# A graph layer on one core: another order of the operations in a pipelined turn, a moved branch target and narrower pick bands

## What was changed

It does four things. The lists of steps on TensorE, VectorE and ScalarE are put in another order, with some lags changed: the edge picks move from the head of TensorE's turn (lag 2) to a place between the turned maxima and update 1 (lag 1), update 2 goes behind the picks of the nodes' maxima, and the final normalisation runs a turn later. VectorE's branch tests the opposite condition, so that the windowed program stands directly behind it. The look-up of the nodes' start rows and the list of end nodes move from VectorE's and GpSimd's set-up into turns 2 to 6 of the loop's unrolled head. The bands of tiles 1 and 2 of the edge picks go from 328 and 356 columns to 284 and 308, with the checks that go with them (the last chunk is left out where its columns are padding).

```diff
-    BANDS = ((0, 0, 284), (3, 284, CH), (1, 28, 356), (2, 156, CH), (4, 412, CH))
+    BANDS = ((0, 0, 284), (3, 284, CH), (1, 60, 344), (2, 180, 488), (4, 412, CH))
...
-    AT_LEAST = ((284, P), (356, 2 * P))
-    BELOW = ((27, P), (155, 2 * P), (283, 3 * P), (411, 4 * P), (CH - 1, WIN))
+    AT_LEAST = ((284, P), (344, 2 * P), (488, 3 * P))
+    BELOW = ((59, P), (179, 2 * P), (283, 3 * P), (411, 4 * P), (CH - 1, WIN))
...
+        def choose_ahead(eng, general, windowed):
+
+            eng.wait_ge(s_misfit, 1)
+            with eng.If(eng.value_load(any_misfit[0:1, 0:1], min_val=0, max_val=1) < 1):
+                windowed()
+            with eng.Else():
+                general()
+            eng.end_ifs()
...
             def windowed():
-                pool.wait_ge(s_found_idx, 1)
-                pool.wait_ge(s_dst_rows, 16)
-                pool.indirect_dma_start(out=found[:, :], ...
+                def find_nodes():
+                    pool.wait_ge(s_found_idx, 1)
+                    pool.wait_ge(s_dst_rows, 16)
+                    pool.indirect_dma_start(out=found[:, :], ...
...
+                    if t == SLOTS + 1:
+                        find_nodes()
...
-                pipeline(act, [(9, update_hidden), (10, deviation), (2, dst_columns), (3, messages), (10, normalise_first), (8, agg_columns),
-                               (7, split_ewindow), (2, hidden), (1, src_columns), (3, message_rows), (10, normalise_last), (0, split_window),
-                               (3, store)], at={})
+                pipeline(act, [(11, deviation), (3, messages), (7, split_ewindow), (8, agg_columns), (11, normalise_first), (11, normalise_last),
+                               (2, hidden), (1, src_columns), (3, message_rows), (0, split_window), (3, store), (1, dst_columns),
+                               (8, update_hidden)], at={})
...
-            (the look-up of the start rows and the list of end nodes, in VectorE's set-up)
+                def find_rows():
+                    dve.wait_ge(s_last_T, 1)
+                    own(dve.tensor_copy(last_row[:, :], small_ps[0:NC, 0:NC]))
...
+                def find_ends():
+                    dve.wait_ge(s_end_lists, 16 * 2)
+                    own(dve.tensor_tensor(same_c[:, :, :], dst_c[:, :, :], next_c[:, :, :], ALU.is_equal))
...
-                pipeline(dve, [(10, moments), (1, pick_columns), (10, factors), (1, window_rest), (10, shifts), (9, residual), (3, node_column),
-                               (7, end_nodes), (3, run_maximum), (7, pick_ends), (2, hidden_rest), (1, src_rest), (9, statistics)],
-                         at={3: find_starts, 5: keep_starts})
+                pipeline(dve, [(1, pick_columns), (11, factors), (1, window_rest), (11, shifts), (3, run_maximum), (7, end_nodes), (9, residual),
+                               (3, node_column), (7, pick_ends), (2, hidden_rest), (1, src_rest), (10, statistics), (10, moments)],
+                         at={2: find_rows, 3: find_ends, 5: find_starts, 6: keep_starts})
...
-            choose(dve, general, windowed)
+            choose_ahead(dve, general, windowed)
...
-                pipeline(pe, [(2, pick_rows), (9, update_2), (3, layer_2), (8, pick_ends), (2, layer_1), (1, turn_rows), (3, turn_maxima),
-                              (9, turn_sums), (8, update_1)], at={4: turn_starts})
+                pipeline(pe, [(3, layer_2), (8, pick_ends), (9, update_2), (2, layer_1), (1, turn_rows), (3, turn_maxima), (1, pick_rows),
+                              (8, update_1), (9, turn_sums)], at={5: turn_starts})
```

More of the change, by code:

```diff
@@ L47, in gnn_layer @@
     GRID = CH // Q
-    AT_LEAST = ((284, P), (356, 2 * P))
-    BELOW = ((27, P), (155, 2 * P), (283, 3 * P), (411, 4 * P), (CH - 1, WIN))
+    AT_LEAST = ((284, P), (344, 2 * P), (488, 3 * P))
+    BELOW = ((59, P), (179, 2 * P), (283, 3 * P), (411, 4 * P), (CH - 1, WIN))
     STEP_AT_LEAST = (56, 156, 264, 372, CH)
     STEP_AT_MOST = (264, 364)
-    CHECKS = CH + 7 * GRID + 8
+    CHECKS = CH + 7 * GRID + 9
     AHEAD = 2
@@ L291, in windowed @@
             def windowed():
-                pool.wait_ge(s_found_idx, 1)
-                pool.wait_ge(s_dst_rows, 16)
-                pool.indirect_dma_start(out=found[:, :], out_offset=None, in_=dst_rows[:, :],
-                                        in_offset=bass.IndirectOffsetOnAxis(ap=row_i[:, 0:1].bitcast(U32), axis=0)).then_inc(s_found, 16)
+                def find_nodes():
+                    pool.wait_ge(s_found_idx, 1)
+                    pool.wait_ge(s_dst_rows, 16)
+                    pool.indirect_dma_start(out=found[:, :], out_offset=None, in_=dst_rows[:, :],
+                                            in_offset=bass.IndirectOffsetOnAxis(ap=row_i[:, 0:1].bitcast(U32), axis=0)).then_inc(s_found, 16)
                 def ewindow_rest(c, slot):
@@ L621, in _ @@
             dve.memset(w12[:, :, :], 1.0).then_inc(s_w_ones, 1)
+            dve.memset(flags[:, CH + 7 * GRID:CHECKS], 0.0)
             dve.memset(max_rows[:, :, :, 0:D], 0.0)
@@ L641, in _ @@
             for n, (j, limit) in enumerate(AT_LEAST + BELOW):
-                last = dve.tensor_scalar(flags[:, at + n:at + n + 1], dst_f[:, j:j + 1], dst_f[:, 0:1], float(limit), ALU.subtract,
+                full = NC if j < TAIL or n >= len(AT_LEAST) else NC - 1
+                last = dve.tensor_scalar(flags[0:full, at + n:at + n + 1], dst_f[0:full, j:j + 1], dst_f[0:full, 0:1], float(limit), ALU.subtract,
                                          ALU.is_lt if n < len(AT_LEAST) else ALU.is_ge)
@@ L654, in _ @@
             split(lambda k: row_part[:, k, :], row_f2[:, 0, :], row_f2[:, 1, :]).then_inc(s_split, 1)
[L655 to L665, removed]
             dve.wait_ge(s_weights, 16 * 10)
@@ L719, in node_column @@
                     dve.tensor_copy(max_rows[:, slot % 2, :, D], end_node[:, bass.ds(c, 1), :].rearrange("p a q -> p (a q)")).then_inc(s_column, 1)
+                def find_rows():
+                    dve.wait_ge(s_last_T, 1)
+                    own(dve.tensor_copy(last_row[:, :], small_ps[0:NC, 0:NC]))
+                    own(dve.tensor_scalar(below[:, 0:NC], last_row[:, :], bound[:, 0:1], None, ALU.is_lt))
+                    own(dve.tensor_reduce(row_count[:, :], below[:, 0:NC], AX.X, ALU.add))
+                    own(dve.tensor_scalar(row_f[:, :], row_count[:, :], float(NC - 1), None, ALU.min))
+                    dve.tensor_copy(row_i[:, :], row_f[:, :]).then_inc(s_found_idx, 1)
+                def find_ends():
+                    dve.wait_ge(s_end_lists, 16 * 2)
+                    own(dve.tensor_tensor(same_c[:, :, :], dst_c[:, :, :], next_c[:, :, :], ALU.is_equal))
+                    own(dve.scalar_tensor_tensor(out=end_node[:, :, :], in0=same_c[:, :, :], scalar=NONE, in1=dst_c[:, :, :],
+                                             op0=ALU.mult, op1=ALU.add))
                 def find_starts():
```

## The computation

```python
def layer(h, w, src, dst, W1, b1, W2, b2, U1, c1, U2, c2):
    msg_in = concatenate([h[src], h[dst], w[:, None]], axis=1)
    msg = relu(msg_in @ W1 + b1) @ W2 + b2
    agg = segment_max(msg, dst, num_segments=n)
    agg = where((deg > 0)[:, None], agg, 0)
    upd_in = concatenate([h, agg], axis=1)
    return relu(upd_in @ U1 + c1) @ U2 + c2

x = layernorm(x + layer(x, edge_weight, src, dst, ...))
```

## Where the time went without the edit

| | before |
|---|---|
| time, median of 3 runs | 947.09 us (946.45 to 949.12) |
| the profiled execution's own time / its span | 946.96 / 945.1 us |
| TensorE busy | 893.5 us (95%) |
| VectorE busy | 831.5 us (88%) |
| ScalarE busy | 770.6 us (82%) |
| GpSimd busy | 558.6 us (59%) |
| from 300 to 600 us: TensorE, VectorE, ScalarE, GpSimd busy | 298.66, 273.33, 259.11, 187.04 us |
| granted TensorE clock from 300 to 600 us | 1.00 |
| from 0 to 40 us: TensorE, VectorE busy | 13.01, 29.23 us |
| from 900 to 945 us: TensorE, VectorE, ScalarE busy | 30.83, 25.53, 28.56 us |

### Profiler output for the unedited kernel

One profiled execution on the slowest core, in us unless ns is written; L12 is line 12 of the kernel. 1 busy time (PEld: TensorE's weight loads), 2 busy tenths in 40 slices (PEclk: granted clock), 3 DMA queues, 4 the chain that ended last, 5 costly groups with the idle time before them and its releaser, 6 DMA issues.

```text
span 945.1 us, 21889 instructions
## 1 busy us (share of the span) xinstructions
PE 893.5 (95%) x4759; PEld 706.5 (75%) x4808; DVE 831.5 (88%) x2700; ACT 770.6 (82%) x1577; POOL 558.6 (59%) x503
## 2 busy tenths in 40 slices
PE   0779999999999999999999999999999999999985
PEld 0667878777787787787777877777777777877853
DVE  7778999999999999999999999999999999999864
ACT  1558888888888888888888888888888888888865
POOL 7766665666656666666565665666656566563121
PEclk9989999999999999999999999999999999999998
DMA  8677676777777777767677676776867767776451
GB/s 257 168 215 205 207 233 205 224 227 213 231 208 219 232 210 230 215 212 230 209 231 212 216 239 201 228 222 206 244 201 227 224 212 235 201 229 195 127 183 52
DMA packets 216667, 199.36 MB, mean 211 GB/s; under 512 B 19134, under 2 KB 171898, under 8 KB 216628
## 3 DMA queue, kind: packets, MB, share of 16 engines
q1 hardware_dynamic: 187878, 145.03, 51.5%
q0 software_dynamic: 12624, 25.92, 11.0%
q10 hardware_dynamic: 16126, 28.01, 7.8%
HBM read 145.21 MB, written 53.67 MB: 210 GB/s over the span
## 4 chain that ended last, share of the span: by engine, by line
PE 90%; DVE 3%; ACT 2%; issue 2%; DMA 2%; DVEq 0%; SPq 0%; ACTq 0%
PE hid_ps L937 11%; PE src_ps L946 10%; PE hid_ps L876 8%; PE hid_ps L877 7%; PE hid_ps L878 7%; PE lo_ps L870 7%; PE lo_ps L927 7%; PE hi_ps L927 6%; PE hi_ps L870 6%; PE msg_ps L907 5%; PE src_ps L857 4%; PE row_ps L953 2%; PE small_ps L953 2%; PE msg_ps L877 2%; PE msg_ps L878 2%; PE msg_ps L876 2%
## 5 line engine op out<-in xcount | busy, mean ns | idle before, releaser
L282 POOL DMA_INDIRECT src_rows<-in_x_dram,src_idx x392 | 403.7, 1030 | 109.4 <-issue 98.3
L307 POOL TENSOR_TENSOR ewindow_lo<-ewindow,window_hi 128x640 fp32r<-128x640 f32 x98 | 152.2, 1553 | 261.9 <-DVE epick L745 242.2
L710 DVE TENSOR_TENSOR_SCAN max_T<-restart,max_T,spare_ps 128x512 f32<-128x512 bf16 x97 | 124.2, 1280 | 37.3 <-ACT spare_ps L518 37.1
L692 DVE TENSOR_SCALAR pick<-place,win_row 128x284 fp32r<-128x284 f16 (+4 forms) x490 | 145.3, 363 | 6.4 <-issue 5.3
L870 PE MATMUL hi_ps<-pick,window_hi 128*128 128x284 f32 (+4 forms) x490 | 131.6, 287 | 9.9 <-DVE window_lo L699 9.9
L745 DVE TENSOR_SCALAR epick<-count,ewin_node 128x264 fp32r<-128x264 f16 (+4 forms) x490 | 137.4, 348 | 0.1
L927 PE MATMUL hi_ps<-epick,window_hi 128*128 128x264 f32 (+4 forms) x490 | 131.7, 291 | 0.7 <-ACT dst_lo L506 0.7
L870 PE MATMUL lo_ps<-pick,window_lo 128*128 128x284 f32 (+4 forms) x490 | 129.0, 299 | 0.0
L927 PE MATMUL lo_ps<-epick,ewindow_lo 128*128 128x264 f32 (+4 forms) x490 | 127.4, 293 | 0.0
L937 PE MATMUL hid_ps<-x_T,u1a 128*128 128x512 f32 x196 | 109.6, 641 | 4.3 <-DVE hid_lo L683 1.0
L946 PE MATMUL src_ps<-hid_T,u 128*128 128x512 f32 x196 | 106.7, 626 | 6.1 <-ACT hid_T L551 6.1
(11 more groups left out here) (127 smaller groups left out, 2122.0 us busy)
## 6 DMA issues: line engine op xcount, KB each, us to landing
ewindow<-msg_rows SPq DMA_DIRECT2D x98, 330.0 KB, 3.5
window<-in_x_dram SPq DMA_DIRECT2D x98, 320.0 KB, 3.3
msg_rows<-max_rows ACTq DMA_DIRECT2D x98, 264.0 KB, 4.1
x_T<-in_x_cols_dram SPq DMA_DIRECT2D x98, 256.0 KB, 3.7
out_dram<-out_rows SPq DMA_DIRECT2D x97, 256.0 KB, 4.3
place<-place_rows SPq DMA_DIRECT2D x98, 128.0 KB, 3.4
restart<-restart_rows SPq DMA_DIRECT2D x98, 128.0 KB, 3.5
src_rows<-in_x_dram,src_idx POOLq DMA_INDIRECT x392
```

The lines of the kernel that those rows point to most:

```text
L282: pool.indirect_dma_start(out=src_rows[:, slot, q, :], out_offset=None, in_=x[:, :], in_offset=bass.IndirectOffsetOnAxis(ap=src_idx[:, c, ...
L307: pool.tensor_tensor(ewindow_lo[:, two, :, :], ewindow[:, slot, :, 0:D], window_hi[:, 2 + two, :, :].bitcast(F32), ALU.subtract).then_inc( ...
L692: last = dve.tensor_scalar(pick[:, two, at], place[:, slot, first:end], win_row[:, tile:tile + 1], None, ALU.is_equal)
L710: dve.tensor_tensor_scan(max_T[:, two, :], restart[:, slot, :], spare_ps[:, :], max_T[:, 1 - two, CH - 1:CH] if later(c, 1) else RESTART, ...
```

## Timing with the edit

The edit saved 3.5% of the run time.

| | before | after |
|---|---|---|
| time, median | 946.77 us (945.38 to 949.12, 4 runs) | 913.88 us (913.10 to 914.66, 4 runs) |
| the profiled execution's own time / its span | 946.96 / 945.1 us | 913.67 / 911.8 us |
| ratio to before | | 0.965, 95% interval 0.9634 to 0.9666 |
| TensorE, VectorE, ScalarE busy, 300 to 600 us | 298.66, 273.33, 259.11 us | 300.00, 288.97, 274.93 us |
| granted TensorE clock, 300 to 600 us | 1.00 | 1.00 |

A forecast was written before the change was run, and what follows sets the result against it. TensorE was taken to bound the kernel, 298.66 of 300 us busy. From 947 us, less 9 for columns, 15 for the order and 4 for the start, plus 2 at the end: 921 us, range 906 to 936.

The forecast's parts named there:

- the order: TensorE's turn: edge picks put before update 1 remove its 0.16 to 0.2 us wait, 16 to 20 us, counted about 15.
- the columns: Edge picks on TensorE: 184 fewer columns at some 0.5 ns save 0.09 us a turn, about 9 us over 98 turns.
- the start: Set-up: VectorE's 5.16 us in "issue" behind its branch lie on the chain; placing the loop program there saves 4 us.
- the end: Emptying pipeline: one more turn of lag gives 2 us back.
- update 1's wait for hid_lo: TensorE's update 1 waits 0.2 us in 26 of some 33 turns; removing it wholly gives 16 to 20 us.
- The discount for VectorE and ScalarE: Steady turns: their loops come within half a microsecond of the turn and the residual's gap shortens, so about 15 us counted.
- The forecast's way to a slower kernel: ScalarE falls behind, TensorE waits 0.4 us a turn instead of 0.2, ending near 956 us; chance of slower 0.07.

## Afterwards

### Why the prediction held, and which of its terms did not

The forecast was 921 us, 906 to 936; measured were 913.9 us against 946.8 us. Its main mechanism was right. Three of its terms were mis-sized, and their errors partly cancel: the order was worth some 27 us in the steady turns (35.9 us less 0.097 us a turn for the columns) and not 15, the start at most 1.5 us and not 4, and the end gave back 4.1 us and not 2. So the total is nearer than its largest term, and that much is luck.

**TensorE bounds, and narrower bands are columns saved: right.** Forecast were 9 us for 92 columns less in each of two products. With the bands alone the kernel took 938.05 us against 946.49 us, 8.4 us less, and taking them back in the changed kernel cost 8.2 us.

**The main cause, update 1's wait for hid_lo: right in kind, too small in size.** Layer 1 and update 1 write the same PSUM bank, and update 1 may start only when ScalarE's hid_hi (0.60 us) and VectorE's hid_lo (0.69 us) have read it. In the old order three groups of transposes stood between them and were too short. With hid_lo made for half of the columns, in the old order and with the old bands, the kernel took 921.60 us, 24.9 us less than before; in TensorE's turn the time came off the turned sums (0.688 to 0.490 us, from their start to the next step's) and update 1 (1.658 to 1.588 us) and off no other step. The same edit in the changed kernel left the turn at 8.664 us against 8.663 (912.48 us against 913.88 us, with ratios to before whose intervals overlap). The new order gets the same by putting the edge picks, 1.26 us, into the gap: hid_lo is done 0.58 us before update 1 starts. The forecast priced this at 16 to 20 us and then counted 15. Two steps failed. First, the price was the idle time of the weight load, 0.2 us in 26 of some 33 turns. The delay is larger: in the old order the turn lost 0.268 us when hid_lo came earlier, which is 24 us over 90 steady turns. A weight load that does not wait begins before the record of the load ahead of it ends (at 447.02 us where that record runs to 447.11), so its shown idle time starts counting too late; and 8 more turns, with 2.5 us, in which the wait's end was put down to "issue", were left out. Second, the count of 15 took a discount off this price, which is the next point. The Trainium skill's "Perfetto Trace Analysis" (Per-engine timelines, Tensor Engine Instruction) says that a TensorE end time in the profile is estimated and not observed. The trace fits that: four transposes show 0.63 us where the next product starts 0.39 us after them. Starts are to be subtracted, not ends.

**The discount for VectorE and ScalarE: wrong.** It was feared that their loops, 8.2 and 7.8 us of work a turn, would take part of the gain back. They did not: relieving VectorE by 0.27 us a turn in the changed kernel left the turn at 8.664 us against 8.663, and the columns counted in full. The forecast's way to a slower kernel, ScalarE late with hid_hi and a wait of 0.4 us, did not occur: from 300 to 600 us no wait of TensorE for hid_lo is left, and it is busy for 300.00 us.

**The start: wrong.** The 5.16 us in which VectorE stood behind its branch were on the chain that ended last, and 4 us were counted for them. With the old branch put back into the changed kernel it took 914.17 us against 913.88 us, no difference that the runs can tell. Behind the branch the loop's program now starts within 0.1 us, but VectorE's second step needs ScalarE's split of the first window, which started at 22.36 us before, at 22.21 us after and at 22.76 us with the old branch put back, so VectorE waits 4.31 us there instead. In the kernel before:

```profile
22.36 0.74 ACT L492 ACTIVATE window_hi<-window 128x640 fp32r<-128x640 f32 x1 [10.69 <-issue]
...
24.71 1.48 DVE L692 TENSOR_SCALAR pick<-place,win_row 128x284 fp32r<-128x284 f16 x5 [5.03 <-issue]
```

The chain had named only the wait that ended last. Its lead over ScalarE was the most that could be won: TensorE's first pick came 3.1 us earlier (27.07 to 23.95 us), and of that 2.3 us stand between two kernels with the old branch, without and with the rest of the change (VectorE's last operation of the set-up, u1b_lo, started at 19.36 and at 17.52 us), and some 0.3 us are the branch's place. Only 1.5 us of it were left at the first update, with the branch and the moved set-up together. The Trainium skill's "Runtime: NRT & Kernel Launch" (Instruction fetch mechanics) has it that a taken branch to a place outside what is already fetched must first fetch it. The traces fit that, though they show the idle time and not the fetch: 5.03 us before and 4.57 us in the run with the old branch stood ahead of VectorE's first operation in the loop, and none where the program follows its branch.

**The end: right in sign, too small.** Counted were 2 us back, measured were 4.1 us. In the last turns of the emptying pipeline a turn takes 6.36 us where it took 5.46. The rows name a new loop (timeline of the changed kernel, all engines; in brackets the idle time and what ended it):

```profile
870.88 1.07 PE L963 MATMUL src_ps<-hid_T,u 128*128 128x512 f32 x2
...
871.99 0.75 DVE L769 SCALAR_TENSOR_TENSOR sum_T<-src_ps,c_col,x_T 128x512 f32<-128x512 f32 x1 [2.11 <-PE src_ps L963]
...
872.65 1.41 DVE L762 TENSOR_SCALAR epick<-count,ewin_node 128x264 fp32r<-128x264 f16 x5
...
874.28 1.53 POOL L317 TENSOR_TENSOR ewindow_lo<-ewindow,window_hi 128x640 fp32r<-128x640 f32 x1 [4.83 <-DVE epick L762]
...
875.91 0.36 PE L944 MATMUL hi_ps<-epick,window_hi 128*128 128x264 f32 x1 [1.48 <-issue]
...
877.24 1.07 PE L963 MATMUL src_ps<-hid_T,u 128*128 128x512 f32 x2
```

Update 2 stands behind the picks of the maxima now; VectorE, as before, adds the residual of update 2 ahead of the matrix for the next picks, and GpSimd's ewindow_lo waits for that matrix: 877.24 - 870.88 = 6.36 us around. In a full turn the loop is hidden under 8.66 us of products. This cause is read from the rows; no run undid it.

What stays open is small: the halved hid_lo brings the old order to 8.793 us a turn, the new order with the old bands stands at 8.760. These 0.03 us, 3 us in all, were not traced to a step: in the new order every step has other neighbours, and steps without a wait moved both ways (with the old bands the turned maxima lost 0.08 us, update 2 and layer 2 together gained 0.08). The half that is still made may keep some of the wait: update 1's weight load starts 0.05 us after hid_lo ends (the median of 74 turns), as it did in the kernel before, and 0.53 us after it in the changed kernel.

### What to carry to other kernels

On an engine that is 99% busy by the profile, subtract the start of each step from the start of the next and compare with the same step, in the same order, where nothing waits; a wait of 0.2 us by its row was 0.27 us here, and one such wait a turn was about three quarters of the gain. In another order the same step can take another time with no wait at all, as the turned maxima did (0.481 and 0.402 us). When two steps share a bank, put as much independent work between them as the eviction needs, here 445.91 - 444.15 = 1.76 us from the start of layer 1's last product to the end of hid_lo; the rest of the new order was worth about 0.03 us a turn. A wait on the critical chain at the start is worth only its lead over the next wait that ends there, so look at what the other engines do in the same stretch before counting it.

### What the hardware showed that was not expected

In the emptying pipeline TensorE's granted clock fell for a while. In the changed kernel it was 1.00 from 860 to 885 us, 0.90 from 885 to 890 and 0.75 from 890 to 895 us; the columns below are the stretch, its length, the busy time of PE, PEld, DVE, ACT and POOL, the clock, the DMA share and GB/s:

```profile
880.00:885.00 5.00, 3.46 (x19) 2.61 (x19) 2.40 (x14) 2.72 (x6) 1.53 (x1) 1.00 0.57 169
885.00:890.00 5.00, 3.32 (x16) 2.47 (x15) 3.46 (x17) 2.87 (x7) 1.53 (x1) 0.90 0.16 61
890.00:895.00 5.00, 4.68 (x16) 2.88 (x14) 2.30 (x8) 3.17 (x7) 0.02 (x1) 0.75 0.14 52
```

These means lie between full speed (2.4 GHz) and half (1.2 GHz): the clock was at the lower level for a part of the stretch. The turn that it fell into took 8.00 us where its neighbours took 6.36, 1.6 us of the 4.1 us that the end gave back. In the 20 us up to 885 us TensorE was busy for 3.5 to 4.2 of 5 us, and for 3.3 in the stretch with 0.90. In the kernel before, whose end kept it busy for 3.55 of 5 us from 900 to 905 us and for 4.1 to 4.5 between 905 and 935 us, the clock stayed at 1.00 there. All four profiled kernels with the new order had such a turn of 8.0 us near their end, and none of the three with the old order. With the old branch put back the profiled run had two, and it was the slowest of its five.
